# Attention with a look-back window: the place before the first segment holds a copy of the first key, and GpSimd adds epsilon

### Which function is being tuned?

```python
x = L0_attn_x                                   # 32 batches, 256 tokens, 128 wide; 16 heads of 8
q, kv = split_heads(x @ Wq), split_heads(x @ Wkv)   # both rotated by cos / sin; keys are the values
qs, kvs = in 8 segments of 32 tokens
# segment 0 looks at itself (causal); segment s > 0 at segments s-1 (all) and s (causal)
attn0 = softmax(masked(qs[0] @ kvs[0].T));  out0 = attn0 @ kvs[0]
attn1 = softmax(masked(qs[s] @ concat(kvs[s-1], kvs[s]).T));  out1 = attn1 @ concat(...)
x = layernorm(x + concat(out0 @ Wo0 + bo0, out1 @ Wo + bo))
e = argmax(x @ wr + br)                         # one of 8 experts per token
x = layernorm(x + gelu(x @ w1[e] + b1[e]) @ w2[e] + b2[e])
```

### What was edited?

The 32 places before a batch's first key are filled with that key, by an addition on GpSimd for each batch, and ScalarE spreads 288 columns instead of 256. The keys of those places give a score that some key of the window gives too, and their values and ones stay zero, so they need no mask: every unit takes the mask over 32 keys. Epsilon is added by GpSimd, in front of the power, and not by VectorE. The zeroing of the places at the start goes.

```diff
-                    lo = SEG if c else 0
-                    pe.matmul(by_head[:, :, lo:WIN], ident_b, mask[:, c, lo:WIN].unsqueeze(1).to_broadcast([P, HALF, WIN - lo]),
+                    pe.matmul(by_head[:, :, SEG:WIN], ident_b, mask.unsqueeze(1).to_broadcast([P, HALF, SEG]),
                               start=True, stop=False, skip_group_check=True)
...
-            def add_eps(u):
-                dve.wait_ge(mv_ready, u + 1)
-                dve.tensor_scalar(veps[:, u % 4], mean_var[:, u % 4, 1:2], EPS, None, ALU.add).then_inc(veps_ready, 1)
...
-            dve.memset(k_pad[:, :, 0:SEG], 0.0)
-            dve.memset(k_own[:, :, :, 0:SEG], 0.0).then_inc(setup_dve, 1)
...
-                if k >= 1:
-                    add_eps(k - 1)
...
-                    ins = act.activation(k_own[:, b % 2, h, SEG:], k_pad[:, b % 2, SEG:], ACT.Identity, scale=cfs("own8")[:, h:h + 1])
+                    ins = act.activation(k_own[:, b % 2, h], k_pad[:, b % 2], ACT.Identity, scale=cfs("own8")[:, h:h + 1])
...
+                nc.gpsimd.tensor_tensor(k_pad[:, b % 2, 0:SEG], by_cos[:, 1, 0:1].to_broadcast([P, SEG]), by_sin[:, 1, 0:1].to_broadcast([P, SEG]),
+                                        ALU.add)
                 nc.gpsimd.tensor_tensor(k_pad[:, b % 2, SEG:], by_cos[:, 1], by_sin[:, 1], ALU.add).then_inc(k_ready, 1)
...
             def normalise(u):
+                pool.wait_ge(mv_ready, u + 1)
+                nc.gpsimd.tensor_scalar(veps[:, u % 4], mean_var[:, u % 4, 1:2], 1.0, EPS, ALU.mult, ALU.add).then_inc(veps_ready, 1)
                 pool.wait_ge(veps_ready, u + 1)
```

More of the change, by code:

```diff
@@ L61 @@
                   ("rev", 8), ("first", 8), ("part", 1), ("half", 1), ("upto", 64), ("before", 64), ("tile", TILES)])
-NB = _layout(CB, [("ident", P), ("mask", 2 * WIN), ("below", P), ("ones", P)])
+NB = _layout(CB, [("ident", P), ("mask", SEG), ("below", P), ("ones", P)])
 def constants():
@@ L96, in constants @@
     query, key = p % SEG, np.arange(SEG)
[L97 to L100, removed]
+    put(b, CB, "mask", np.where(key[None, :] > query[:, None], MASKED, 0.0))
     put(b, CB, "below", p[:, None] < p[None, :])
@@ L140, in layer @@
         ident, ident_b = cfs("ident"), cbs("ident")
-        mask = cbs("mask").rearrange("p (c n) -> p c n", c=2)
+        mask = cbs("mask")
         xT = sb("xT", [P, X_RING, SEQ])
@@ L279, in _ @@
             load_turned(2)
-            sp.wait_ge(setup_dve, 3)
+            sp.wait_ge(setup_dve, 2)
             for i in range(2):
@@ L699, in _ @@
             deviation(last)
-            add_eps(last)
             g = GROUPS - 1
@@ L842, in _ @@
                           w2.rearrange("e (c p) n -> p e c n", p=P)).then_inc(w2_in, 16)
-            act.wait_ge(setup_dve, 3)
-            act.activation(prob_t[:, 0, 0, 0:1], k_pad[:, 0, 0:1], ACT.Exp)
+            act.wait_ge(setup_dve, 2)
+            act.activation(prob_t[:, 0, 0, 0:1], v_rows[:, 0, 0, HD:VALS], ACT.Exp)
             act.wait_ge(table_in, 16)
@@ L942, in send @@
                                              in_=row[:, u % ROWS], in_offset=None).then_inc(row_out[u % ROWS], 16)
-            pool.wait_ge(setup_dve, 3)
+            pool.wait_ge(setup_dve, 2)
             add_halves(0)
```

### Where does the old version spend its time?

The page is one execution under the profiler, slowest core; times in us unless marked ns, Lnnn a source line. Parts: engine busy times, 40 slices in busy tenths (PEclk is TensorE's granted clock), DMA queues, the critical chain, the costliest instruction groups (busy, mean ns, idle before and its releaser), DMA issues.

```text
span 515.8 us, 22108 instructions
## 1 busy us (share of the span) xinstructions
PE 449.6 (87%) x7770; PEld 332.2 (64%) x7771; DVE 405.8 (79%) x1405; ACT 284.2 (55%) x823; POOL 356.2 (69%) x499
## 2 busy tenths in 40 slices
PE   3899999999999999999999997108898999999990
PEld 2465666566665665666666655108887999999980
DVE  5599999999999999999999996604656666666661
ACT  3466666676665766766756663004554555555550
POOL 2335578778878788788787776643767677777774
PEclk9999999999999999999999998558999999999995
DMA  7624243343343343433433421146777677878850
GB/s 212 158 63 96 70 100 92 79 101 91 87 109 85 82 105 84 104 88 91 105 84 78 100 66 41 53 125 164 201 204 205 203 217 214 218 213 217 226 156 0
DMA packets 85014, 64.27 MB, mean 125 GB/s; under 512 B 41506, under 2 KB 72548, under 8 KB 84928
## 3 DMA queue, kind: packets, MB, share of 16 engines
q1 hardware_dynamic: 68160, 28.18, 23.5%
q10 hardware_dynamic: 12288, 26.05, 18.8%
q0 software_dynamic: 4480, 8.87, 4.8%
HBM read 49.18 MB, written 14.34 MB: 123 GB/s over the span
## 4 chain that ended last, share of the span: by engine, by line
PE 59%; ACT 15%; issue 7%; DMA 7%; DVE 5%; POOL 3%; SPq 1%; POOLq 0%; ACTq 0%; DVEq 0%
PE S L480 12%; PE T L490 10%; ACT k_own L813 9%; PE T L366 8%; PE S L356 6%; PE M L380 5%; PE M L324 5%; ACT prob_t L804 3%; DMA w_tile<-w_with_b 3%; PE M L414 3%; PE M L415 3%; PE S L344 2%; PE M L411 2%; PE M L388 2%; DMA k_rows<-v_own 2%
## 5 line engine op out<-in xcount | busy, mean ns | idle before, releaser
L880 ACT ACTIVATE hidT<-S,w_tile 128x128 f32<-128x128 f32 x284 | 81.2, 368 | 81.6 <-PE S L480 79.5
L813 ACT ACTIVATE k_own<-k_pad,cf_sb 128x256 f32<-128x256 f32 x256 | 108.7, 503 | 2.7 <-POOL k_pad L914 2.7
L804 ACT ACTIVATE prob_t<-T 128x512 f32<-128x512 f32 x128 | 69.6, 595 | 50.2 <-PE T L366 50.0
L983 POOL DMA_INDIRECT out<-done_rows,token_i x71 | 73.3, 1033 | 20.1 <-issue 18.0
L480 PE MATMUL S<-rowsT,w_tile 128*128 128x128 f32 x568 | 78.4, 282 | 7.7 <-DMA w_tile<-w_with_b 5.4
L534 DVE TENSOR_REDUCE neg_max<-S 128x16 f32<-128x1024 f32 x64 | 77.6, 1212 | 2.9 <-PE S L356 2.9
L490 PE MATMUL T<-w_sb,hidT 128*128 x568 | 78.6, 281 | 0.6 <-ACT hidT L880 0.4
L540 DVE TENSOR_TENSOR below_max<-S,neg_max 128x1024 f32<-128x1024 f32 x64 | 77.7, 1215 | 0.1
L480 PEld LDWEIGHTS S<-rowsT,w_tile 128*128 128x128 f32 x568 | 70.2, 194 | 11.9 <-DVE rowsT L742 6.0
L941 POOL DMA_INDIRECT routed_rows<-row,place_i x64 | 68.9, 1077 | 11.6 <-issue 11.4
L927 POOL TENSOR_TENSOR rstd<-veps,cf_sb 128x1 f32<-128x1 f32 x64 | 36.2, 566 | 53.5 <-DVE veps L574 53.0
(11 more groups left out here) (106 smaller groups left out, 715.4 us busy)
## 6 DMA issues: line engine op xcount, KB each, us to landing
w_tile<-w_with_b ACTq DMA_DIRECT2D x71, 322.0 KB
v_own<-k_rows SPq DMA_DIRECT2D x128, 72.0 KB, 2.5
rows_in<-routed_rows SPq DMA_DIRECT2D x71, 66.0 KB, 3.1
k_rows<-v_rows SPq DMA_DIRECT2D x32, 144.0 KB, 2.0
xT<-x_turned SPq DMA_DIRECT2D x32, 128.0 KB, 3.4
x_in<-in_x SPq DMA_DIRECT2D x32, 128.0 KB, 3.7
out<-done_rows,token_i POOLq DMA_INDIRECT x71, 3.7
routed_rows<-row,place_i POOLq DMA_INDIRECT x64, 2.6
```

What stands on the lines that cost most here:

```text
L804: act.activation(prob_t[:, u % 2, 4 * half:4 * half + 4].rearrange("p n q -> p (n q)"), T[:, half], ACT.Exp, scale=SCALE).then_inc(prob_re ...
L813: ins = act.activation(k_own[:, b % 2, h, SEG:], k_pad[:, b % 2, SEG:], ACT.Identity, scale=cfs("own8")[:, h:h + 1])
L880: ins = act.activation(hidT[:, j % 2, c * P:(c + 1) * P], S[:, j % 2, c * P:(c + 1) * P], ACT.Gelu, bias=w1_tile[:, j % W1_RING, FF + c:FF ...
L983: nc.gpsimd.indirect_dma_start(out=out_rows, out_offset=bass.IndirectOffsetOnAxis(ap=token_i[:, j:j + 1], axis=0), in_=done_rows[:, j], in ...
```

### How long did it take before?

| | before |
|---|---|
| time, median of 3 (lowest to highest) | 517.07 us (513.98 to 522.59) |
| the profiled execution | 517.74 us, span 515.8 us |
| busy in 200 to 300 us (attention) | PE 96.58, DVE 97.59, ACT 65.03, POOL 79.47 us |
| chain that ended last | PE 59%, ACT 15% (k_own, L813, 9%), DVE 5%, POOL 3%; mask product (L344) 2% |
| mask product (L344), mean of one | 379 ns with 512 columns, 273 ns with 256 |
| epsilon on DVE (L574), mean of one | 147 ns |
| k_own copy on ACT (L813), mean of one | 503 ns |
| POOL's wait for epsilon (rstd, L927), 30 to 320 us | 44.6 us in 50 waits |

### Faster or slower?

The kernel now needs 0.77% more time.

Over 21 runs each, the median went from 515.24 us to 518.11 us; the ratio after to before is 1.0077, with a 95% interval of 1.0058 to 1.0095. That is a loss of 4.0 us (0.0077 of 515.24; by the interval 3.0 to 4.9), small but clear of the noise. The two medians by themselves differ by less, 2.9 us. In the experiment with the copies back at 256 columns one execution, of 527.27 us, was in a slower state of the chip and is left out of the ratio, not of the median.

What follows compares the result with a forecast made beforehand. In attention, TensorE and VectorE are each about 97% busy; the chain runs mostly through TensorE, once per batch through ScalarE. Sum: 4.5 - 0.6 - 1.3 - 0.3 = 2.3 us slower, 519.4 us, range 513 to 525.

Steps and rivals of the forecast that it cites:

- The copies: Attention, ScalarE's five k_own copies before the turned_sb copy: 28 ns longer each, 0.14 us per batch, some 4.5 us slower.
- The dearer reading: Same five key copies: if a column costs 1.45 ns instead of 0.87 ns, the loss is 7 us; no chance given.
- its small credit: Attention, narrower mask in even units, hidden behind the exponentials: about 0.02 us per batch gained, 0.6 us in all.
- The rival reading: Narrow-mask experiment: mask lies on the path, 0.2 us per batch, 6 to 7 us back, ratio 0.987; no chance given.
- The credits: Gains taken off the copies' 4.5 us: 0.6 us for the mask, 1.3 for VectorE's epsilon, 0.3 for the starting memsets.
- VectorE's epsilon: VectorE loses 64 additions of 147 ns, delaying TensorE only in about one unit of four: 1.3 us gain.
- the memsets: Zeroing at the kernel's start goes: 0.3 us gain.
- GpSimd's added work: Epsilon addition and key fill, perhaps 0.6 us per batch, against 44.6 us of GpSimd waiting for epsilon: counted as nothing.
- The rival: GpSimd's 0.6 us per batch delays keys, wholly on the chain: 20 us, 537 us; slower by over 2% had chance 0.04.
- The rival on the other side: VectorE sets the pace more often; all 64 epsilon additions come back: 9 us gain, 510 us; no separate chance given.

### Why was the prediction right, and what it missed?

The main cause of the loss is the length of ScalarE's key copies: 288 columns instead of 256. The copies of 288 columns and the key fill, put alone into the kernel before, give a ratio of 1.0083 (1.0053 to 1.0114); the whole change gives 1.0077 (1.0058 to 1.0095). With the copies alone back at 256 columns, the changed kernel is at 1.0022 (0.9992 to 1.0051).

**The copies were priced right.** The forecast was 28 ns for 32 more columns and 0.14 us per batch, on the path, about 4.5 us. A copy went from 503 to 530 ns, the five in a row from 2.10 to 2.23 us, and even units without routing (without the picking of experts, which comes in every second even unit) from 4.42 to 4.55 us; 0.13 us times 32 batches is 4.2 us. They are on the path because ScalarE's list has them between the exponentials and the copy that the output product waits for. The dearer reading, 1.45 ns a column and 7 us, is refuted: the measured 27 ns for 32 columns are 0.84 ns a column. The Trainium skill, "ScalarE: Activation LUTs", What ACT_TABLE_LOAD costs, gives 0.833 ns per element for every function, and the trace agrees.

**The mask was rightly counted as hidden, but even its small credit did not come.** It was said that the wide mask hides behind the exponentials and that only 0.02 us per batch, 0.6 us in all, would come back. The 0.02 us are in the trace: the values start 0.74 us after the exponentials' start instead of 0.76. But even units without routing take 4.42 us with either mask, and the narrow mask alone gave a ratio of 1.0023 (1.0001 to 1.0044), so no gain. The rival reading, that the 0.43 us for which the chain of waits names the mask's line is time that can be saved, would have given 0.987. The chain named the mask because it ended about when the exponentials did.

**The credits were the weak terms of the sum.** Beside the mask's 0.6 us the forecast took off 1.3 us for VectorE's epsilon and 0.3 us for the memsets. That left 2.3 us of loss, where the ratio gives 4.0. Two of the three did not come: the mask's, and that of the memsets, for which no row had been given (they took 0.6 us, but VectorE's first maximum starts at 15.51 us without them and at 15.43 with them). The relief from epsilon is there in a routing unit of usual length: 4.69 us with epsilon on VectorE, 4.57 us with it on GpSimd (medians), 1.9 us over 16 such units. The 1.3 us had no working of its own; one unit in four at 147 ns would have been 2.4. But with the longer copies and GpSimd's fill of the 32 places, and epsilon on VectorE, the same units had first gone from 4.51 to 4.69 us, 0.18 and not 0.13, and in the profile after three routing units came late: 4.83, 5.01 and 5.22 us, together 1.35 us over 4.57 (before, one stands out, with 4.81). In the last two the expert step `keyed` took 0.65 us beside GpSimd's query addition, which had come late. Neither was in the forecast. All this is read from one profile of each kernel, and such late units differ from profile to profile. The times cannot settle it: with epsilon put back on VectorE the kernel is at 1.0083 (1.0042 to 1.0124), which neither shows nor excludes a credit of 1.3 us.

**The nearness of the time was in part luck.** The forecast of 519.4 us started from 517.07 us, a median of three; over 21 runs the kernel before is at 515.24 us. So the time after, 518.11 us, lies 1.3 us below the forecast, although the loss was larger than forecast.

**GpSimd's added work was rightly counted as no delay of the keys.** The rival was 20 us more; its 537 us left out the other terms. With the copies alone back at 256 columns, and all of GpSimd's added work in place, the kernel was at 1.0022 (0.9992 to 1.0051), at most 2.6 us. Its wait for VectorE in front of the normalising took the work up: 44.6 us of waiting before and 17.9 us after, between 30 and 320 us. What was not seen is that its instructions can hold VectorE up without any semaphore. The rival on the other side, that all 64 epsilon additions come back and the kernel gets faster, is refuted by the loss; its 510 us counted the 1.3 us twice and should have been 511.3.

**The parts do not add up, and the fill is the reason.** The longer copies alone, without the fill, cost 3.56% (534.19 against 514.48 us), of which some 4 us are the copies; in 12 routing units VectorE's score addition, a step of the picking of experts, took 1.76 to 1.95 us instead of 0.18 us. With the fill added it took 0.23 us and the loss fell to 0.83%; with the narrow mask added instead, the loss stayed at 4.07%. The addition's place in VectorE's order goes with it: in the four kernels without the fill (the one before, and it with the longer copies, with the narrow mask, and with both) it was held up, for 0.75 to 1.95 us, in all 24 units in which it started 0.88 us after VectorE's shuffle, and in none of 32 in which it started 0.82 to 0.83 us after it. The longer copies make the difference, since the output product waits for them and VectorE's `resid` for that. What exactly lets the addition through ahead of the short fill, and not ahead of the 256-column addition that starts at the same distance, is not shown by the traces and stays open.

### What carries over to other kernels?

A shorter instruction brings nothing where another one ends last at the same wait, even if the chain of waits names it; compare a unit that already has the short form with one that has the long form. A few columns more are paid in full where copies stand in an engine's list ahead of something that the busiest engine waits for. Test the parts of a change in pairs as well as alone where VectorE and GpSimd work side by side: here one part alone cost more than four times the whole.

### What did the runs show of the hardware?

A VectorE addition of 128x32 with both inputs in SBUF, whose record starts 0.29 us ahead of a GpSimd addition, ended only after two GpSimd additions in a row, 1.77 us after its start; when free it takes 0.18 us. In the kernels without the short GpSimd fill, a shift of 0.06 us in VectorE's order separated the units in which the addition was held up (24 of 24, for 0.75 to 1.95 us) from those in which it was not (32 of 32, at most 0.19 us). `resid` and the batch statistics, which read PSUM and SBUF or SBUF once, took at most 0.30 us in every run. The Trainium skill, "SBUF — State Buffer", SBUF: two separate sides, says that VectorE operations with two SBUF inputs and GpSimd operations share a port pair under an exclusive lock (for such a VectorE operation, against GpSimd operations that read SBUF), that whichever starts first gets it for the whole instruction and that the other blocks. The trace agrees that the blocking is whole; that it is this port is not shown by a run here. By the records of the two additions the order is the other way round: the loser's starts first. An indirect DMA of GpSimd was already running when it did, 1.09 us long, and may have been what held it first; but the same DMA also ran in units in which the addition took 0.18 us. That the loser stayed blocked over several GpSimd instructions is this trace's own.
